# Self attention of a decoder kernel: VectorE sums and takes statistics of tile n + 3 at the end of step n instead of tile n + 2 in its middle

## The chip, the cores and the metric

One Trainium2 chip, one core. The metric is the device time in microseconds of one execution of the whole kernel. The engines are called as in the profile: PE (TensorE matmul) and PEld (its weight loads), DVE (VectorE), ACT (ScalarE), POOL (GpSimd), SP (SyncE).

## The reference

The kernel computes two decoder layers on x of 8 x 256 x 512 floats: a gated linear recurrence, cross attention, a mixture of 8 experts, self attention, channel attention and a mixture of 16 experts, each on a layer norm of x and added to x. The change lies in the self attention alone:

```
mixed = layernorm(x) @ w_qkv.T + b_qkv          # 16 heads of 32
scores = q . k / sqrt(32); scores = where(causal, scores, -10000)
ctx = softmax(scores) . v
x = x + ctx @ w_dense.T + b_dense
```

x is here the sum of the stream and of the two expert results of each token, which the mixture before it has left in memory as rows (`y_rows`), with a weight for each.

## The kernel before, in words

`build` calls the stages one after the other; each ends with a barrier of all engines. `self_attend` (L1117) works on 16 tiles of 128 tokens x 512 channels, all of x in SBUF. Step n attends tile n. Each engine has its own program of 16 steps, and semaphores alone tie them together; `lookahead_pairs` (L70) makes a loop of two steps per turn out of most of them and writes the last ones out.

- **POOL**, written out for all 16 steps (L1395 to L1426). `power` (L1396) makes 1 / sqrt(variance + eps) with two tiny instructions; `gather` (L1402) issues two indirect DMAs that fetch the two expert results of a tile into one of two buffers (`result`), once the sums that read the buffer before are done; L1426 adds the output bias `bd` to the tile (`based`), once the tile's normalized copy is made. In step n it does `power(n + 2)`, `gather(n + 4)`, and the bias of tile n.
- **DVE** (L1348). In step n: three instructions of the softmax on the scores (L1352 copies what the mask lets through, L1357 takes the maximum of each head, L1359 subtracts it), ACT's exponential, then the transposition of the probabilities (L1361), their sums and reciprocals (L1362, L1365), the biases of q and k of tile n + 1 (L1334, L1337), the product of the context with the reciprocals (L1370, `ctx_done`), then `normalize(n + 2)`, the bias of v of tile n + 1 (L1341), and the sum of the tile with the dense product (L1379, `added`). `normalize` (L1308) is two weighted sums of the gathered results into the tile (L1314), the statistics (L1318, L1321), a wait for POOL's `power`, and the normalized tile `xn` (L1323).
- **PE** (L1224). In step n: scores (L1234), q and k of tile n + 1 (L1215), context (L1247), v of tile n + 1 (L1221), transposition of the context (L1256), transposition of `xn` of tile n + 2 (L1205), dense product (L1264). The transposition of `xn` waits for `xn_done`; the dense product, behind it in the queue, waits for ACT's copy of the transposed context (`cT_done`). q of the next step waits for `added` of this one, as it overwrites the same PSUM buffer.
- **ACT** (L1291): the exponential (L1293), the copy of the transposed context (L1297), the copy of the transposed `xn` (L1288).
- **SP** stores tile n when `added` says so (L1196).

The part of DVE's step that the change cuts in two:

```
nc.vector.tensor_tensor(ctx, c_ps, heads(inv), ALU.mult)   # L1370, ctx_done
if n + 2 < STEPS: normalize(n + 2, s)                      # L1314 to L1324
if more: bias_v(n + 1, 1 - s)                              # L1341
dve.wait_ge(based, n + 1); dve.wait_ge(d_full, n + 1)
nc.vector.tensor_tensor(tile(n), tile(n), d_ps[:], ALU.add) # L1379, added
```

Of the kernel before, what the change touches and what calls it, by code (L numbers as in the profile page):

```python
# [69 lines left out]
def lookahead_pairs(eng, steps, step, ahead, alone=0):  # L70


    turns = (steps - ahead) // 2
    for n in range(2 * alone):
        step(n, n % 2)
    with eng.Fori(alone, turns) as k:
        for s in range(2):
            step(2 * k + s, s)
    for n in range(2 * turns, steps):
        step(n, n % 2)  # L80
# [1036 lines left out]
def self_attend(nc, x, y_rows, pos, pos_weights, weights, b_qk, b_v, b_dense, mask_dram, other_dram, ident_dram, x_out):  # L1117
# [9 lines left out]
    STEPS = N // P  # L1127
# [6 lines left out]
    with Stage(nc, "sattn") as st:  # L1134
# [42 lines left out]
        FIRST = 2  # L1177
# [6 lines left out]
        def tile(n):  # L1184
            return x[:, bass.ds(n * D, D)]

        with nc.Block() as block:
# [117 lines left out]

            @block.vector
            def _(dve):
                def normalize(n, s):  # L1308
                    for c in range(TOP):

                        dve.wait_ge(gathered[c][s], 8 * (n - s + 2))
                        if c > 0:
                            dve.wait_ge(x_summed, TOP * n + c)
                        nc.vector.scalar_tensor_tensor(tile(n), result[c][s][:], pos_weights[:, c, bass.ds(n, 1)], tile(n),  # L1314
                                                       ALU.mult, ALU.add).then_inc(x_summed, 1)
                    dve.wait_ge(x_summed, TOP * (n + 1))
                    dve.sem_inc(sums_seen, 1)
                    nc.vector.bn_stats(stats[:], tile(n)).then_inc(stats_done, 1)  # L1318
                    dve.wait_ge(stats_done, n + 1)
                    dve.sem_inc(stats_seen, 1)  # L1320
                    nc.vector.bn_aggr(mean_var[s][:], stats[:]).then_inc(aggr_done, 1)  # L1321
                    dve.wait_ge(rstd_done, n + 1)
                    nc.vector.tensor_scalar(xn[s][:], tile(n), mean_var[s][:, 0:1], rstd[s][:], ALU.subtract,  # L1323
                                            ALU.mult).then_inc(xn_done, 1)  # L1324

                def bias_qk(n, s):
                    def wide(b):
                        return b.unsqueeze(2).to_broadcast([P, DC, P])

                    def chunks(ps):  # L1330
                        return ps[:].rearrange("p (c t) -> p c t", c=DC)

                    dve.wait_ge(q_full, n + 1)
                    nc.vector.scalar_tensor_tensor(q[s][:], chunks(q_ps), SCALE, wide(bq_scaled[:]), ALU.mult,  # L1334
                                                   ALU.add).then_inc(q_done, 1)
                    dve.wait_ge(k_full, n + 1)
                    nc.vector.tensor_tensor(k[s][:], chunks(k_ps), wide(bqk[:, 1]), ALU.add).then_inc(k_done, 1)  # L1337

                def bias_v(n, s):
                    dve.wait_ge(v_full, n + 1)  # L1340
                    nc.vector.tensor_tensor(v[s][:], v_ps[:], bv[:], ALU.add).then_inc(v_done, 1)  # L1341

                def heads(ap):
                    return ap.unsqueeze(2).to_broadcast([P, HEADS, BLK])

                LINKS = 4

                def step(n, s):  # L1348
                    more = not isinstance(n, int) or n + 1 < STEPS
                    dve.wait_ge(s_full, n + 1)  # L1350
                    dve.sem_inc(seen_wait, 1)
                    nc.vector.copy_predicated(  # L1352
                        kept[:].rearrange("p (r m) k -> p r m k", r=HC),
                        seen[:].unsqueeze(1).unsqueeze(1).to_broadcast([P, HC, DC, BLK]),
                        s_ps[:, :, 0:P].rearrange("p r (m k) -> p r m k", m=DC)).then_inc(chain, 1)
                    dve.wait_ge(chain, LINKS * n + 1)
                    nc.vector.tensor_reduce(top[:], kept[:], AX.X, ALU.max).then_inc(chain, 1)  # L1357
                    dve.wait_ge(chain, LINKS * n + 2)
                    nc.vector.tensor_tensor(shifted[:], kept[:], heads(top[:]), ALU.subtract).then_inc(shift_done, 1)  # L1359
                    dve.wait_ge(exp_done, n + 1)  # L1360
                    nc.vector.transpose(probs_t[:], probs[:]).then_inc(pt_done, 1)  # L1361
                    nc.vector.tensor_reduce(total[:], probs[:].rearrange("p (h k) -> p h k", h=HEADS), AX.X,  # L1362
                                            ALU.add).then_inc(chain, 1)
                    dve.wait_ge(chain, LINKS * n + 3)
                    nc.vector.reciprocal(inv[:], total[:]).then_inc(chain, 1)  # L1365
                    dve.wait_ge(chain, LINKS * n + 4)
                    if more:
                        bias_qk(n + 1, 1 - s)
                    dve.wait_ge(c_full, n + 1)
                    nc.vector.tensor_tensor(ctx[:].rearrange("p (h d) -> p h d", h=HEADS),  # L1370
                                            c_ps[:].rearrange("p (h d) -> p h d", h=HEADS),
                                            heads(inv[:]), ALU.mult).then_inc(ctx_done, 1)
                    if not isinstance(n, int) or n + 2 < STEPS:
                        normalize(n + 2, s)
                    if more:
                        bias_v(n + 1, 1 - s)
                    dve.wait_ge(based, n + 1)
                    dve.wait_ge(d_full, n + 1)
                    nc.vector.tensor_tensor(tile(n), tile(n), d_ps[:], ALU.add).then_inc(added, 1)  # L1379

                nc.vector.memset(eps[:], EPS).then_inc(consts, 1)
                nc.vector.memset(minus_half[:], -0.5).then_inc(consts, 1)
                for n in range(FIRST):
                    normalize(n, n)
                dve.wait_ge(loaded, 16 * LOADS)
                nc.vector.tensor_scalar(bq_scaled[:], bqk[:, 0], SCALE, None, ALU.mult).then_inc(consts, 1)
                dve.wait_ge(consts, 3)
                bias_qk(0, 0)
                bias_v(0, 0)
                lookahead_pairs(dve, STEPS, step, 2)  # L1390

            gather_seen = st.sem("gather_seen")

            @block.gpsimd
            def _(pool):  # L1395
                def power(n, s):  # L1396
                    pool.wait_ge(aggr_done, n + 1)
                    nc.gpsimd.tensor_tensor(var_eps[:], mean_var[s][:, 1:2], eps[:], ALU.add).then_inc(eps_added, 1)
                    pool.wait_ge(eps_added, n + 1)
                    nc.gpsimd.tensor_tensor(rstd[s][:], var_eps[:], minus_half[:], ALU.pow).then_inc(rstd_done, 1)  # L1400

                def gather(n):  # L1402

                    if n > 1:
                        pool.wait_ge(x_summed, TOP * (n - 1))
                        pool.sem_inc(gather_seen, 1)
                    for c in range(TOP):
                        pool.indirect_dma_start(result[c][n % 2][:], None, y_rows[:, :],  # L1408
                                                bass.IndirectOffsetOnAxis(ap=pos[:, c, n:n + 1], axis=0)).then_inc(gathered[c][n % 2], 16)

                xn_seen = st.sem("xn_seen")
                for n in range(2):
                    gather(n)
                pool.wait_ge(consts, 2)
                for n in range(FIRST):
                    power(n, n)
                    gather(n + 2)
                pool.wait_ge(loaded, 16 * LOADS)
                for n in range(STEPS):
                    if n + FIRST < STEPS:  # L1420
                        power(n + FIRST, n % 2)
                    if n + 4 < STEPS:
                        gather(n + 4)
                    pool.wait_ge(xn_done, n + 1)
                    pool.sem_inc(xn_seen, 1)
                    nc.gpsimd.tensor_tensor(tile(n), tile(n), bd[:], ALU.add).then_inc(based, 1)  # L1426


def channel_attend(nc, x_in, ctx_in, ctx_t, x):
# [997 lines left out]
```

## Time and profile before

| what | us |
|---|---|
| median of 3 runs (2016.32 to 2018.35) | 2017.03 |
| the profiled execution, its own time | 2018.39 |
| its span, first to last instruction | 2016.7 |
| self attention's 16 steps, first scores to the barrier | 1056.6 to 1361.8 of the span |
| steps 1 to 11, each | 18.87 to 18.94 |

The profile is of one execution; its times run from the first instruction of the span. A row of the order of time gives start, duration, engine, line, operation, output <- inputs and count, and in brackets how long the engine sat idle before it and what ended that. Steps are told by their scores (L1234), which start one each.

### The profile page before, as it was taken

The numbers are of one execution on the slowest core, as the hardware profiler recorded it, in microseconds if no ns is written. First come the engines' busy times: TensorE is split into PE (matmuls) and PEld (weight loads), VectorE is DVE, ScalarE is ACT, GpSimd is POOL, SyncE is SP. The second block draws the span as 40 slices with busy tenths as digits, with TensorE's granted clock in tenths as the row PEclk, the third lists the DMA queues.
The fourth block names the chain that finished last, engine by engine and source line by source line (L and its number), as shares of the span: only waits on it lengthen the run. The fifth ranks groups of instructions, "written<-read, shape, count | busy, mean of one in ns | idle before, by whom it ended". The sixth has DMA issues, their size and how long they took to land. (4 is left out here: it accounts for less than half of the span.)

```text
span 2016.7 us, 38177 instructions
## 1 busy us (share of the span) xinstructions
PE 1759.1 (87%) x13196; PEld 1092.8 (54%) x13196; DVE 972.0 (48%) x1878; ACT 651.2 (32%) x1181; POOL 472.8 (23%) x583
## 2 busy tenths in 40 slices
PE   6994957999999914999969999978979999999987
PEld 5882431222222202888857767743444458888866
DVE  5566977888888534222225555535654211111111
ACT  3561331777777712322211111102221012222211
POOL 1001335244444401510011221100011112233332
PEclk9996985999999966999979999988979999999989
DMA  3014879677886248743121111104251036485652
GB/s 128 12 41 157 267 254 170 119 126 123 133 133 108 34 122 324 229 155 110 42 80 33 47 42 36 37 17 157 94 177 69 21 106 197 105 235 149 168 118 37
DMA packets 139573, 237.35 MB, mean 118 GB/s; under 512 B 24240, under 2 KB 70248, under 8 KB 138848
## 3 DMA queue, kind: packets, MB, share of 16 engines
q1 hardware_dynamic: 98848, 159.00, 30.7%
q0 software_dynamic: 21248, 51.89, 11.0%
q10 hardware_dynamic: 19392, 25.43, 3.5%
q8 instruction: 41, 0.67, 0.1%
q14 instruction: 44, 0.36, 0.1%
HBM read 166.04 MB, written 69.57 MB: 117 GB/s over the span
## 5 line engine op out<-in xcount | busy, mean ns | idle before, releaser
L1964 PEld LDWEIGHTS moe_gu_ps<-moe_xsT,moe_wgu 128*128 128x128 f32 (+1 forms) x3104 | 358.9, 187 | 44.7 <-issue 43.0
L1964 PE MATMUL moe_gu_ps<-moe_xsT,moe_wgu 128*128 128x128 f32 (+1 forms) x3104 | 361.8, 276 | 4.9 <-issue 4.0
L968 DVE TENSOR_REDUCE xatt_neg_max<-xatt_s_ps 128x1 f32<-128x512 f32 x512 | 318.5, 683 | 71.4 <-PE xatt_s_ps L894 71.0
L1027 ACT ACTIVATE xatt_probs<-xatt_s_ps 128x1024 f32<-128x1024 f32 x256 | 251.1, 1020 | 95.1 <-PE xatt_s_ps L911 95.0
L894 PE MATMUL xatt_s_ps<-xatt_k,xatt_q 102*128 102x512 bf16 x512 | 186.8, 406 | 34.4 <-DMA xatt_v<-v_aug 29.7
L2211 DVE TENSOR_TENSOR moe_act_t<-moe_gate,moe_gu_ps 128x128 f32<-128x128 f32 (+1 forms) x194 | 55.4, 287 | 283.5 <-ACT moe_gate L2039 283.5
L1972 PE MATMUL moe_y_ps<-moe_wd,moe_act_t 128*128 128x512 f32 (+1 forms) x388 | 182.4, 601 | 6.6 <-DVE moe_act_t L2211 6.6
L2039 ACT ACTIVATE moe_gate<-moe_gu_ps 128x128 f32<-128x128 f32 (+1 forms) x194 | 53.7, 277 | 389.7 <-PE moe_gu_ps L1964 389.6
L911 PE MATMUL xatt_s_ps<-xatt_q,xatt_k 105*128 105x512 bf16 x512 | 153.3, 382 | 0.8 <-ACT xatt_probs L1027 0.2
L894 PEld LDWEIGHTS xatt_s_ps<-xatt_k,xatt_q 102*128 102x128 bf16 x512 | 40.9, 98 | 197.1 <-DVE xatt_neg_max L968 116.2
L903 PE MATMUL xatt_out_ps<-xatt_probs,xatt_v 128*32 128x512 f32 x1024 | 136.4, 604 | 0.7 <-ACT xatt_probs L1027 0.7
L2262 POOL DMA_INDIRECT moe_ring<-moe_xn,moe_slot_token x92 | 88.8, 965 | 183.3 <-ACT moe_xs L2028 54.1
L1972 PEld LDWEIGHTS moe_y_ps<-moe_wd,moe_act_t 128*128 128x128 f32 (+1 forms) x388 | 68.6, 193 | 64.1 <-issue 38.9
L2275 POOL DMA_INDIRECT out<-moe_y,moe_slot_row x32 | 50.7, 1585 | 176.3 <-DVE moe_y L2219 86.7
L2219 DVE TENSOR_SCALAR moe_y<-moe_y_ps,moe_slot_weight 128x512 f32 x40 | 30.0, 750 | 119.8 <-PE moe_y_ps L1972 97.8
L1914 PE MATMUL moe_gu_ps<-moe_ring,moe_wgu 128*128 128x512 f32 (+1 forms) x192 | 85.0, 602 | 1.2 <-ACTq L2013 1.2
L911 PEld LDWEIGHTS xatt_s_ps<-xatt_q,xatt_k 105*128 105x128 bf16 x512 | 48.7, 99 | 64.2 <-ACT xatt_probs L1027 13.4
L1872 PE MATMUL moe_y_ps<-moe_ident,moe_ring 128*128 128x128 f32 x128 | 23.7, 346 | 51.7 <-DMA moe_rw<-in_moe_router 40.1
L1512 PE MATMUL cattn_s_ps<-cattn_xn,cattn_src 128*128 128x512 f32 x128 | 57.8, 606 | 12.2 <-DMA cattn_src<-in_ctx 12.2
L1408 POOL DMA_INDIRECT sattn_result<-y_rows,attn_pos x32 | 34.0, 1061 | 134.3 <-POOLq L53 126.4
L1215 PE MATMUL sattn_q_ps<-sattn_xT,attn_wq 128*128 128x128 f32 x512 | 63.9, 285 | 0.9 <-ACT sattn_xT L1288 0.9
L2028 ACT ACTIVATE moe_xs<-moe_ring 128x512 f32 (+1 forms) x81 | 50.3, 621 | 37.5 <-POOLq L2267 26.3
(262 smaller groups left out, 2461.0 us busy)
## 6 DMA issues: line engine op xcount, KB each, us to landing
moe_wd<-in_moe_w_down SPq DMA_DIRECT2D x24, 512.0 KB, 7.4
moe_wgu<-in_moe_w_gate SPq DMA_DIRECT2D x16, 704.0 KB, 4.7
moe_wgu<-in_moe_w_up SPq DMA_DIRECT2D x16, 704.0 KB, 6.9
y_rows<-moe_y SPq DMA_DIRECT2D x37, 256.0 KB, 2.3
v_aug<-xproj_v_out POOLq DMA_DIRECT2D x8, 1024.0 KB, 5.9
xatt_v<-v_aug SPq DMA_DIRECT2D x32, 256.0 KB
moe_xn<-moe_ring ACTq DMA_DIRECT2D x8, 1024.0 KB, 7.2
k_parts<-xproj_part ACTq DMA_DIRECT2D x16, 384.0 KB, 6.6
```

The lines of the kernel that those rows point to most:

```text
L894: nc.tensor.matmul(s1_ps[:, s1_bank(g, job)], q[slot][0:MAX_ROW, h, t * P:(t + 1) * P], k[slot][0:MAX_ROW, h, :], start=True, stop=True).t ...
L903: mm = nc.tensor.matmul(out_ps[at, :], v[slot][:, t, at], probs[:, 2 * (t % 2) + h // 2, h % 2], start=(t == 0), stop=(t == S_TILES - 1), ...
L911: mm = nc.tensor.matmul(s2_ps[:, pair, r], k[slot][0:DEPTH, h, t * P:(t + 1) * P], q[slot][:, h, :], start=True, stop=True)
L968: nc.vector.tensor_reduce(neg_max[g % 2][:, j:j + 1], s1_ps[:, bank], AX.X, ALU.max, negate=True).then_inc(max_done, 1)
L1027: nc.scalar.activation(probs[:, u % 4], s2_ps[:, u % 2], ACT.Exp).then_inc(exp_done, 1)
L1215: mm = nc.tensor.matmul(out[:, m * P:(m + 1) * P], w[:, c, m * P:(m + 1) * P], xT[s][:, c], start=(c == 0), stop=(c == DC - 1))
L1512: mm = nc.tensor.matmul(s_ps[:, e], src[s][:, c, e * P:(e + 1) * P], xn[s][:, c], start=(c == 0), stop=(c == CC - 1))
L1914: mm = nc.tensor.matmul(gu_ps[0:size, 2 * (m % 2) + g], sgu[:, g, c, at:at + size], xT[:, c, b * BLK:(b + 1) * BLK], start=(c == 0), stop= ...
L1964: mm = nc.tensor.matmul(gu_ps[0:size, m, g * P:(g + 1) * P], wgu[s][:, g, c, at:at + size], xsT[:, c], start=(c == 0), stop=(c == DC - 1))
L1972: mm = nc.tensor.matmul(y_ps[:, 0], act_t[0:size, m], wd[s][0:size, m], start=(m == 0), stop=(m == FT - 1))
L2211: nc.vector.tensor_tensor(act_t[0:size, m], gate[0:size, m], gu_ps[0:size, m, P:2 * P], ALU.mult).then_inc(act_done, 1)
L2262: pool.indirect_dma_start(ring[:, at:at + D], None, xn_rows[:, :], bass.IndirectOffsetOnAxis(ap=slot_token[:, n:n + 1], axis=0)).then_inc( ...
```

## The change

`normalize` is cut in two. Its first part, `prepare` (two sums of the gathered results, statistics), is done for tile n + 3 at the end of step n, after the bias of v and ahead of the last sum of the step; `prepare(2)` is done once before step 0. What remains of `normalize` (the wait for POOL's `power`, and `xn` of tile n + 2) stays behind the product of the context. On POOL, the bias of tile n now comes ahead of `power(n + 3)` and `gather(n + 5)`, with `power(2)` and `gather(4)` put before the loop, so that the order of POOL's instructions is what it was. DVE's program now writes out the last 4 steps, not 2.

```diff
-                def normalize(n, s):
+                def prepare(n, s):
                     for c in range(TOP):
                         dve.wait_ge(gathered[c][s], 8 * (n - s + 2))
...
                     nc.vector.bn_aggr(mean_var[s][:], stats[:]).then_inc(aggr_done, 1)
+
+                def normalize(n, s):
                     dve.wait_ge(rstd_done, n + 1)
                     nc.vector.tensor_scalar(xn[s][:], tile(n), mean_var[s][:, 0:1], rstd[s][:], ALU.subtract,
                                             ALU.mult).then_inc(xn_done, 1)
...
                         normalize(n + 2, s)
                     if more:
                         bias_v(n + 1, 1 - s)
+                    if not isinstance(n, int) or n + 3 < STEPS:
+                        prepare(n + 3, 1 - s)
                     dve.wait_ge(based, n + 1)
                     dve.wait_ge(d_full, n + 1)
...
-                for n in range(FIRST):
-                    normalize(n, n)
+                prepare(0, 0)
+                normalize(0, 0)
+                prepare(1, 1)
+                normalize(1, 1)
...
                 bias_v(0, 0)
-                lookahead_pairs(dve, STEPS, step, 2)
+                prepare(2, 0)
+                lookahead_pairs(dve, STEPS, step, 4)
...
-                for n in range(FIRST):
-                    power(n, n)
+                for n in range(FIRST + 1):
+                    power(n, n % 2)
                     gather(n + 2)
                 pool.wait_ge(loaded, 16 * LOADS)
                 for n in range(STEPS):
-                    if n + FIRST < STEPS:
-                        power(n + FIRST, n % 2)
-                    if n + 4 < STEPS:
-                        gather(n + 4)
                     pool.wait_ge(xn_done, n + 1)
                     pool.sem_inc(xn_seen, 1)
                     nc.gpsimd.tensor_tensor(tile(n), tile(n), bd[:], ALU.add).then_inc(based, 1)
+                    if n + 3 < STEPS:
+                        power(n + 3, (n + 1) % 2)
+                    if n + 5 < STEPS:
+                        gather(n + 5)
```

## Rows read from the trace of the kernel before

**Rows 1.** The head of the page: the span.
```profile
span 2016.7 us, 38177 instructions
```
**Rows 2.** Stretches of steps 5, 14 and 15: busy us (count) by engine, PEclk, DMA.
```profile
1151.24:1170.12 18.88, 17.94 (x346) 13.33 (x345) 9.83 (x16) 3.48 (x10) 4.23 (x5) 1.00 0.13 42
1323.07:1341.49 18.42, 17.55 (x342) 12.94 (x341) 7.09 (x11) 1.42 (x5) 0.00 (x0) 1.00 0.05 16
1341.49:1361.77 20.28, 10.08 (x269) 5.93 (x268) 5.70 (x9) 1.42 (x5) 0.00 (x0) 0.75 0.08 28
```
**Rows 3.** Who waited for whom, 1076 to 1322: us in total, times, longest.
```profile
PE sattn_xT_ps L1205 <- DVE sattn_xn L1323: 14.3, 13, 1.9
```
**Rows 4.** PE in order of time: step 0, step 5, step 14, step 15.
```profile
1056.63 1.29 PE L1234 MATMUL sattn_s_ps<-sattn_k,sattn_q 32*32 32x32 f32 x128
...
1164.55 0.60 PE L1256 MATMUL sattn_k_ps<-sattn_ident,sattn_ctx 128*128 128x128 f32 x4
1166.09 0.66 PE L1205 MATMUL sattn_xT_ps<-sattn_ident,sattn_xn 128*128 128x128 f32 x4 [0.94 <-DVE sattn_xn L1323]
1166.59 3.60 PE L1264 MATMUL sattn_q_ps<-attn_wd,sattn_ctxT 128*128 128x512 f32 x8
...
1323.07 1.29 PE L1234 MATMUL sattn_s_ps<-sattn_k,sattn_q 32*32 32x32 f32 x128
1336.38 0.60 PE L1256 MATMUL sattn_k_ps<-sattn_ident,sattn_ctx 128*128 128x128 f32 x4
1337.86 3.70 PE L1264 MATMUL sattn_q_ps<-attn_wd,sattn_ctxT 128*128 128x512 f32 x8 [0.88 <-ACT sattn_ctxT L1297]
1341.49 1.29 PE L1234 MATMUL sattn_s_ps<-sattn_k,sattn_q 32*32 32x32 f32 x128
1346.61 1.93 PE L1247 MATMUL sattn_xT_ps<-sattn_v,sattn_probs_t 32*32 32x32 f32 x128 [3.84 <-issue]
...
1351.41 5.75 PE L1264 MATMUL sattn_q_ps<-attn_wd,sattn_ctxT 128*128 128x512 f32 x8 [0.87 <-ACT sattn_ctxT L1297]
```
**Rows 5.** DVE in order of time, step 5: from the context to the bias of v.
```profile
1161.13 0.69 DVE L1370 TENSOR_TENSOR sattn_ctx<-sattn_xT_ps,sattn_inv 128x512 f32<-128x512 f32 x1 [0.53 <-PE sattn_xT_ps L1247]
1161.73 0.74 DVE L1314 SCALAR_TENSOR_TENSOR attn_x<-sattn_result,attn_pos_weights,attn_x 128x512 f32 x1
...
1164.37 0.18 DVE L1321 BATCH_NORM_AGGREGATE sattn_mean_var<-sattn_stats 128x2 f32<-128x6 f32 x1
...
1165.49 0.55 DVE L1323 TENSOR_SCALAR sattn_xn<-attn_x,sattn_mean_var,sattn_rstd 128x512 f32 x1 [0.94 <-POOL sattn_rstd L1400]
```
**Rows 6.** DVE in order of time, end of step 14.
```profile
1336.58 0.69 DVE L1341 TENSOR_TENSOR sattn_v<-sattn_v_ps,sattn_bv 128x512 f32<-128x512 f32 x1 [2.93 <-PE sattn_v_ps L1221]
...
1341.66 0.69 DVE L1379 TENSOR_TENSOR attn_x<-attn_x,sattn_q_ps 128x512 f32<-128x512 f32 x1 [4.39 <-PE sattn_q_ps L1264]
```
**Rows 7.** DVE and PE in order of time, step 0.
```profile
1056.74 0.69 DVE L1341 TENSOR_TENSOR sattn_v<-sattn_v_ps,sattn_bv 128x512 f32<-128x512 f32 x1 [3.18 <-PE sattn_v_ps L1221]
...
1058.08 0.73 DVE L1352 COPY_PREDICATED sattn_kept<-sattn_seen,sattn_s_ps 128x512 f32<-128x512 int32 x1 [0.64 <-PE sattn_s_ps L1234]
...
1060.95 0.71 DVE L1361 STREAM_TRANSPOSE sattn_probs_t<-sattn_probs 128x512 f32<-128x512 f32 x1 [0.70 <-ACT sattn_probs L1293]
...
1065.19 1.29 PE L1247 MATMUL sattn_xT_ps<-sattn_v,sattn_probs_t 32*32 32x32 f32 x128
1065.30 0.69 DVE L1337 TENSOR_TENSOR sattn_k<-sattn_k_ps,sattn_bqk 128x512 f32<-128x512 f32 x1 [1.97 <-PE sattn_k_ps L1215]
```
**Rows 8.** POOL's bias of the tile in steps 5 and 13, DVE beside it.
```profile
1168.19 1.27 POOL L1426 TENSOR_TENSOR attn_x<-attn_x,sattn_bd 128x512 f32<-128x512 f32 x1
...
1317.45 3.91 POOL L1426 TENSOR_TENSOR attn_x<-attn_x,sattn_bd 128x512 f32<-128x512 f32 x3
1317.52 1.48 DVE L1323 TENSOR_SCALAR sattn_xn<-attn_x,sattn_mean_var,sattn_rstd 128x512 f32 x1 [0.93 <-POOL sattn_rstd L1400]
```
**Rows 9.** One tile: the gathers of the results, issue to landing.
```profile
DMA to landing us min/median/max: 3.3/3.6/6.9
```

## The prediction, made before the change was run

> **What bounds it now.** I read from the whole to the step: the head of the page, the stretches, the list of waits, then one step in order of time. The span is 2016.7 us [rows 1]; the profiled execution took 2018.39, so 1.7 lie around the span. In the stretches of the steps [rows 2] PE is busy for 17.94 of the 18.88 us of step 5, at a granted clock of 1.00: PE sets the pace, and what can be gained is the 0.94 that it stands still. The list of waits names that 0.94: the transposition of `xn` (L1205) waited for DVE 13 times, 14.3 us in all [rows 3]. The order of time shows where it lies [rows 4]: in step 5 the context's transposition starts at 1164.55, that of `xn` only at 1166.09, and the dense product right behind it at 1166.59. DVE's side of it [rows 5]: the context is done at 1161.82, then DVE does the sums and statistics from 1161.73 to 1164.55, waits 0.94 for POOL's `power`, and has `xn` at 1166.04. So `xn` is late by a chain that the change takes out of this place.
>
> The wait of 0.94 is not what can be won, since the dense product waits for something else too: ACT's copy of the transposed context. Step 14 shows this alone, as it has no `xn` left to make: its dense product starts 1.48 us after the context's transposition (1336.38 to 1337.86), after 0.88 us of waiting for ACT [rows 4]; in step 5 it is 2.04 us. That is what is late next.
>
> **The change, part by part.**
>
> *The sums and statistics leave the place behind the context.* `xn` of tile n + 2 then follows the context directly: `power` for it ran a step earlier, and `xn` takes 0.55, so it is done some 0.6 us after the context, near 1162.4 on step 5's scale, 2 us ahead of the context's transposition. PE no longer waits for it. The four transpositions of `xn` go into the 0.88 us in which PE waits for ACT: they put off the dense product by 0.50 in step 5 (1166.09 to 1166.59), so 0.38 is left over. A step then takes what step 14 takes, 18.42 [rows 2]. Fourteen steps, 0 to 13, have an `xn` to make; they run from 1056.63 to 1323.07 [rows 4], 266.44 us. Fourteen times 18.42 is 257.88. **The gain is 8.56 us.** Some 2 of it lie in steps 12 and 13: there no gather follows `power`, POOL's bias of the tile runs beside `xn`, and `xn` takes 1.48 where it took 0.55 in step 5 [rows 5, 8]. The change ends that meeting, since `power` and the bias run long before `xn`. Bounds: if the transpositions found no room at all beside ACT's copy, each step would lose 0.50 and 7.0 of the 8.56 would go; if the dense product keeps the 3.60 of step 5 against step 14's 3.70, 14 times 0.10, 1.4, comes on top. I take step 14 as it is, as nearest to the new step.
>
> *The same work comes at the end of step n.* From the first sum to the end of the statistics it takes 2.82 us (1161.73 to 1164.55) [rows 5]: the bias of v moves forward to when v is ready, and then DVE has only to wait for the dense product. In step 14 that wait is 4.39 us (bias of v to 1337.27, last sum from 1341.66) [rows 6]. 2.82 goes into 4.39, with 1.5 to spare: cost 0. Queued behind it are the last sum, the softmax of the next step, and through `added` PE's next q and SP's store. If the cover went, what lies over 4.39 would be paid in every step. The waits for the gathers add nothing: a gather lands 3.3 to 6.9 us after its issue [rows 9], and that of tile n + 5 is issued as soon as the buffer is read at the end of step n, two steps ahead of its use.
>
> *`prepare(2)` before step 0.* DVE's bias of v ends at 1057.43 and the softmax started at 1058.08 [rows 7]; 2.82 us put in between move the softmax to about 1060.3, 2.2 later. The transposed probabilities are then ready at 1063.9, not 1061.66, and PE wants them for the context at 1065.19: 1.3 to spare. The bias of k, which waited 1.97 for PE, comes 0.3 late at most, ahead of the context's end. Cost 0; with the cover gone 2.2, once.
>
> *POOL.* The order of its instructions is unchanged; `power`, the two gathers and the bias of the next tile start when the statistics end. In step 5 the bias started 3.64 us and ended 4.91 us after the statistics (1164.55; 1168.19 and 1.27) [rows 5, 8]. It will lie at the step's seam, beside the next softmax, and its tile is wanted a whole step later: cost 0. How far DVE and POOL hinder each other there is a rival below.
>
> *DVE's last four steps written out.* Step 14 was written out before and took less than step 5 [rows 2], so 0; as an upper bound I set the 0.46 between those two for each of the two steps more, 0.9.
>
> *Clock.* Steps run at 1.00, the upper level of 2.4 GHz; step 15 falls to 0.75 on average after PE stood still for 3.84 us, and its context and dense product take 1.93 and 5.75 where step 0 and step 14 have 1.29 and 3.70 [rows 2, 4, 7]: 2.7 us. Steps 14 and 15 are not touched, so I take 0, but where the clock falls may shift: 2.7 either way.
>
> **Sum.** Span 2016.7 - 8.56 = 2008.1, profiled execution 2018.39 - 8.56 = 2009.8. The median of the runs, 2017.03, lies 1.36 under the profiled execution, so the forecast for it is **2008.5**.
>
> **Rivals.**
>
> 1. *The whole wait goes.* All 14 waits for `xn` (14.3 in 13, near 15.4 with step 0) would give 2001.6. Against it: the 0.88 for ACT in step 14, which is there without any `xn`. Chance 0.
>
> 2. *The transpositions do not fit.* PE does its queue in order: if ACT's copy comes later than in step 14, or the transpositions longer than 0.50 hold up the dense product, up to 7.0 goes: 2015.5 at worst, 2012 at half. For it: only 0.38 is left over. Against: ACT has nothing else to do then. Chance 0.09, half of it within 0.2% of before.
>
> 3. *The softmax meets POOL: slower.* The place is the seam. On step 14's scale `prepare` would end at 1340.1, so POOL works until 1345.0; the softmax starts 1.45 after the scores, as in step 0 [rows 7], so near 1342.9. Up to 2.1 us of it lie beside POOL. What a meeting can cost is in the trace: `xn` took 1.48 beside POOL's bias, not 0.55 [rows 5, 8], and a whole bias is 1.27. If each of the four DVE instructions up to the transposed probabilities waited out 1.27, that were 5.1 us a step. The probabilities have 3.53 to spare (1061.66 to 1065.19) [rows 7], so 1.55 would reach PE in 14 steps: 21.7, less 8.56, so 2030 and slower. It decides at 4.1 us of delay a step: 3.53 plus 8.56 / 14. Against it: DVE waiting for POOL to the very end of its work would lose 2.1, which is under 3.53. Chance 0.04. The Trainium skill (SBUF — State Buffer, "Who interferes with whom") has a rule that speaks for the meeting: a DVE instruction with two SBUF inputs contends with a GpSimd instruction that reads SBUF, and whoever comes second waits for the other's whole instruction. By that rule the subtraction L1359 would wait for the end of POOL's bias, about 0.6 us a step, which the 3.53 hide, and the time would be the forecast's. The row of `xn` beside the bias is of that kind, though `xn` has one SBUF tensor.
>
> 4. *It doesn't change the pace.* PE's queue could wait for something that the trace of before hides behind `xn`, with steps of 18.8 still, and only the meeting in steps 12 and 13 ends: 2 us, 2015. Chance 0.05, most of it within 0.2%.
>
> **How the numbers follow.** A measurement of this kernel tells about 0.2%, 4.0 us, from no change. The forecast (steps near 18.4) has 0.82, rivals 2 to 4 the other 0.18. Faster by over 0.2%: 0.82, half of rival 2 and a tenth of rival 4, 0.87; within 0.2%: what is left of these two, 0.09; slower: rival 3, 0.04. The range: the clock's 2.7, half the spread of the runs shown, 1.0, and the 0.5 by which the pace of step 14 may be off over 14 steps (0.04 each) on either side of 2008.5 give 2004.3 to 2012.7; the 1.4 for the dense product below, the 0.9 for written-out steps and the 2.2 before step 0 lie inside, and so does the better half of rival 2.
>
> **What would show it.** Right: in the steps' stretches 18.4 us with the same 17.9 busy; `xn` directly behind the context at 0.55 us, in all 14 steps; the wait of PE for `xn` gone from the list, and in its place a wait of the dense product for ACT of 0.2 to 0.4; the last sum still ending a wait for PE, of about 1.5 us; the bias of k still waiting for PE. Wrong: steps over 18.6; a last sum that starts well after the dense product's end; the context's product (L1247) waiting for the transposed probabilities; a DVE softmax longer than 0.73, 0.69 and 0.69 by more than 3.5 together; or a stage that is shorter by 8 us while the later stages are longer by as much.

## The result and the profile after

Twelve runs of each kernel, side by side: 2015.53 us after (2010.95 to 2018.46), 2018.83 before (2015.92 to 2022.57), a ratio of 0.9981 with an interval of 0.9972 to 0.9989. By that ratio the change takes 3.8 us (2.2 to 5.7) off where 8.5 were forecast, and the median lies above the range. The profiled execution took 2015.33 us, with this span on the head of the page:

```profile
span 2013.6 us, 38174 instructions
```

From the scores of step 0 to those of step 15 it is 1336.27 - 1054.07 = 282.20 us, against 1341.49 - 1056.63 = 284.86 before [rows 4]: 2.66 less, not 8.56. So the missing 5.9 is inside the steps. Steps 12 and 13, which took 19.81 and 19.80 before, take 18.42 each, 2.77 less together; step 0 takes 18.42 and not 19.03, 0.61 less; steps 1 to 11 are no shorter, but 0.72 longer together. Steps 5, 12 and 14 of the changed kernel, in the view of stretches (length, then busy us and count of PE, PEld, DVE, ACT and POOL, granted clock, DMA share, GB/s), answer to [rows 2]:

```profile
1148.32:1167.27 18.95, 18.42 (x345) 13.60 (x345) 9.84 (x16) 3.38 (x10) 3.98 (x6) 1.00 0.13 42
1281.01:1299.43 18.42, 17.98 (x346) 13.37 (x345) 9.84 (x16) 2.10 (x9) 1.64 (x4) 1.00 0.04 15
1317.85:1336.27 18.42, 17.55 (x342) 12.94 (x341) 7.10 (x11) 1.41 (x5) 0.00 (x0) 1.00 0.05 16
```

Step 12, which has an `xn` to make, takes the 18.42 of step 14, as forecast. Step 5 takes 18.95, but not because PE waits: it stands still for 0.53 in step 5 as against 0.44 in step 12, and is busy for 18.42 as against 17.98. The same instructions take longer. PE in order of time shows which; it answers to [rows 4] (the scores of steps 0, 5, 6, 12, 13 and 15, and the end of step 5):

```profile
1054.07 1.29 PE L1234 MATMUL sattn_s_ps<-sattn_k,sattn_q 32*32 32x32 f32 x128
...
1148.32 1.82 PE L1234 MATMUL sattn_s_ps<-sattn_k,sattn_q 32*32 32x32 f32 x128
...
1162.16 0.60 PE L1256 MATMUL sattn_k_ps<-sattn_ident,sattn_ctx 128*128 128x128 f32 x4
1162.60 0.60 PE L1205 MATMUL sattn_xT_ps<-sattn_ident,sattn_xn 128*128 128x128 f32 x4
1163.64 3.70 PE L1264 MATMUL sattn_q_ps<-attn_wd,sattn_ctxT 128*128 128x512 f32 x8 [0.44 <-ACT sattn_ctxT L1297]
1167.27 1.81 PE L1234 MATMUL sattn_s_ps<-sattn_k,sattn_q 32*32 32x32 f32 x128
...
1281.01 1.29 PE L1234 MATMUL sattn_s_ps<-sattn_k,sattn_q 32*32 32x32 f32 x128
...
1299.43 1.29 PE L1234 MATMUL sattn_s_ps<-sattn_k,sattn_q 32*32 32x32 f32 x128
...
1336.27 1.29 PE L1234 MATMUL sattn_s_ps<-sattn_k,sattn_q 32*32 32x32 f32 x128
```

The end of the step is what the forecast drew: the context's transposition, `xn`'s right behind it with no wait, then the dense product 1.48 after the first of them, after 0.44 of waiting for ACT. The scores are not: 128 products of 32x32 take 1.29 in steps 0 and 12 to 15, and 1.81 to 1.83 in steps 1 to 11. Eleven times 0.53 is 5.8, the part of the gain that is missing. Steps 1 to 11 are just those that begin with a gather. What else goes on there, at the scores of step 6 (PEld, POOL and DVE in order of time):

```profile
1166.90 1.00 POOL L1416 DMA_INDIRECT sattn_result<-y_rows,attn_pos  x1 [0.18 <-issue]
1167.27 1.38 PEld L1234 LDWEIGHTS sattn_s_ps<-sattn_k,sattn_q 32*32 32x32 f32 x126 [0.76 <-issue]
...
1167.56 0.69 DVE L1384 TENSOR_TENSOR attn_x<-attn_x,sattn_q_ps 128x512 f32 x1 [1.76 <-PE sattn_q_ps L1264]
1168.21 0.95 POOL L1416 DMA_INDIRECT sattn_result<-y_rows,attn_pos  x1 [0.30 <-issue]
1168.84 0.13 PEld L1234 LDWEIGHTS sattn_s_ps<-sattn_k,sattn_q 32*32 32x32 f32 x2 [0.19 <-issue]
...
1169.26 0.74 DVE L1355 COPY_PREDICATED sattn_kept<-sattn_seen,sattn_s_ps 128x512 f32<-128x512 int32 x1 [1.01 <-PE sattn_s_ps L1234]
```

POOL makes the two indirect DMAs of the gather from 0.37 ahead of the scores until 0.08 behind their end. Before, it made them beside `xn` and the dense product: they follow `power`, whose end let `xn` start at 1165.49 in step 5 [rows 5], and end ahead of the bias at 1168.19 [rows 8]. The releaser of the gap ahead of the last two weight loads is "issue": no semaphore held them. The stretches of 0.1 us, for the scores' instructions alone (PE, PEld), show where the stream stops (behind the counts stand the granted clock, the DMA share and GB/s):

```profile
1168.00:1168.10 0.10, 0.10 (x36) 0.10 (x24) 1.00 0.00 0
1168.10:1168.20 0.10, 0.10 (x27) 0.10 (x14) 1.00 0.00 0
1168.20:1168.30 0.10, 0.10 (x15) 0.03 (x2) 1.00 0.00 0
...
1168.50:1168.60 0.10, 0.10 (x25) 0.10 (x18) 1.00 0.00 0
1168.60:1168.70 0.10, 0.10 (x18) 0.05 (x6) 1.00 2.60 328
1168.70:1168.80 0.10, 0.07 (x6) 0.00 (x0) 1.00 1.71 205
```

The weight loads, one ahead of each product, fall from 0.10 to 0.03 us of the slice in which the second indirect DMA begins (1168.21) and to nothing at 1168.70, at a granted clock of 1.00 throughout. Record by record, over the eleven steps, no new load starts for 0.21 to 0.23 us some 0.84 after the scores' start, and for 0.28 to 0.30 us at some 1.27. Counted from the start of the first indirect DMA that is 1.21 and 1.65, and from the start of the second 0.08 ahead and 0.34 behind. At the later stop the data of the first begin to move as well: the DMA share is 0 up to 1168.60 and 2.60 in the slice behind it.

The list of waits from 1072 to 1282 (total us, times, longest) answers to [rows 3]; the row `PE ... <- DVE xn` is gone from it:

```profile
DVE sattn_k L1340 <- PE sattn_k_ps L1215: 21.9, 11, 2.0
DVE attn_x L1384 <- PE sattn_q_ps L1264: 21.2, 12, 1.8
...
PE sattn_q_ps L1264 <- ACT sattn_ctxT L1297: 4.8, 11, 0.4
```

The last sum (L1384) and the bias of k (L1340) still end waits for PE, so DVE has slack in both places.

### The profile page after: what moved, and what is told of

Its sections match the earlier page's. It is cut to its first block and busy times, and to the rows that moved or that the text cites. A ratio compares the mean times of both kernels' runs of the same rounds, so it can differ in the third digit from the quotient of the medians.

```text
span 2013.6 us, 38174 instructions
## 1 busy us (share of the span) xinstructions
PE 1765.1 (88%) x13196; PEld 1096.8 (54%) x13196; DVE 970.2 (48%) x1878; ACT 649.2 (32%) x1181; POOL 470.0 (23%) x583
## 5 line engine op out<-in xcount | busy, mean ns | idle before, releaser
L1264 PE MATMUL sattn_q_ps<-attn_wd,sattn_ctxT 128*128 128x512 f32 x128 | 62.2, 630 | 7.9 <-ACT sattn_ctxT L1297 7.9
L1215 PE MATMUL sattn_q_ps<-sattn_xT,attn_wq 128*128 128x128 f32 x512 | 63.1, 283 | 0.9 <-ACT sattn_xT L1288 0.9
```

The source lines that it names most:

```text
L1215: mm = nc.tensor.matmul(out[:, m * P:(m + 1) * P], w[:, c, m * P:(m + 1) * P], xT[s][:, c], start=(c == 0), stop=(c == DC - 1))
L1264: mm = nc.tensor.matmul(d_ps[:], ctxT[:, c], wd[:, c], start=(c == 0), stop=(c == DC - 1))
```

## The experiments

The theory, A in the expectations: while POOL makes indirect DMAs, PE's stream of small instructions stops, and the change has moved that work from beside long products to beside the scores. Rivals: what slows the scores is the data that the gathers move, or DMA issuing on POOL as such, or something else that the change put at the seam. The kernel is the changed one unless "before" is said.

**1. The gather later.** It waits for the next step's `xn`; all of DVE's order stays.

```diff
                     if n + 5 < STEPS:
+                        pool.wait_ge(xn_done, n + 4)
+                        pool.sem_inc(xn_seen, 1)
                         gather(n + 5)
```

> The changed kernel, with one wait more on POOL: gather(n + 5) is held until xn of step n + 1 is made, so that its two indirect DMAs run beside v and the dense product, as in the kernel before, and not beside the scores. Theory A (the gathers beside the scores hold up the scores' 128 small products, 1.81 us instead of 1.29 in 11 steps, 0.53 each): scores 1.29 in all steps, steps 1 to 11 at 18.42, self attention 5.8 us shorter than in the changed kernel and 8.5 shorter than before, so near 2010 where before has 2018. Theory B (something else of the new order slows the scores: the sums and statistics beside the dense product, or POOL's bias and SP's store at the seam): scores still 1.81, steps still 18.95, time as the changed kernel.

Measured: 2006.93 us, a ratio of 0.9949 (0.9936 to 0.9963) to before, faster than both kernels. PE, POOL and DVE around step 5's end, in order of time:

```profile
1157.53 0.54 DVE L1326 TENSOR_SCALAR sattn_xn<-attn_x,sattn_mean_var,sattn_rstd 128x512 f32 x1
...
1160.28 0.96 POOL L1416 DMA_INDIRECT sattn_result<-y_rows,attn_pos  x1 [0.30 <-issue]
...
1161.15 1.95 DVE L1315 SCALAR_TENSOR_TENSOR attn_x<-sattn_result,attn_pos_weights,attn_x 128x512 f32 x1
1161.26 1.28 POOL L1430 TENSOR_TENSOR attn_x<-attn_x,sattn_bd 128x512 f32<-128x512 f32 x1
...
1165.45 1.29 PE L1234 MATMUL sattn_s_ps<-sattn_k,sattn_q 32*32 32x32 f32 x128
...
1165.74 0.69 DVE L1384 TENSOR_TENSOR attn_x<-attn_x,sattn_q_ps 128x512 f32 x1 [0.56 <-PE sattn_q_ps L1264]
```

The scores take 1.29 in all steps, the steps 18.41 to 18.42 (step 0: 18.47), and from the scores of step 0 to those of step 15 it is 276.30, which is 8.56 less than before: the forecast's term to the hundredth. The gather now lies beside v, whose product takes 3.70 as ever, and beside the two transpositions behind it. It isn't free of cost elsewhere: a sum on DVE takes 1.95 instead of 0.74 beside POOL's bias, but the last sum still has 0.56 in hand.

**2. Before, with the gather put at the scores.** Two idle sums on POOL were to carry it there.

```diff
+        idle = [st.sb(f"idle{i}", [P, D]) for i in range(2)]
...
-                    if n + 4 < STEPS:
-                        gather(n + 4)
                     pool.wait_ge(xn_done, n + 1)
                     pool.sem_inc(xn_seen, 1)
                     nc.gpsimd.tensor_tensor(tile(n), tile(n), bd[:], ALU.add).then_inc(based, 1)
+                    if n + 4 < STEPS:
+                        for i in range(2):
+                            nc.gpsimd.tensor_tensor(idle[i][:], bd[:], bd[:], ALU.add)
+                        gather(n + 4)
```

> The kernel before, with POOL's order in a step turned to power, bias of the tile, two idle sums of 128 x 512, gather, so that the indirect DMAs start some 4 us later, at the start of the scores. Nothing of DVE's order changes. Theory A: the scores take about 1.8 us in the steps with a gather, steps near 19.4 instead of 18.88, the time about 6 us above the kernel before. Theory B: scores 1.29, time as before.

Measured: 2033.23 us, a ratio of 1.0073 (1.0057 to 1.0088). It missed its aim and says nothing of A: the indirect DMAs started 2.02 and 0.72 us ahead of the scores, which took 1.29. What it paid for was another meeting, that of POOL's bias with `xn` in every step (1.48 instead of 0.55), and steps of 19.83; in three steps of 21.5 the clock fell too (0.92 on average), after PE had stood still for 1.89.

**3. No indirect DMA, the same bytes.** All gathers become plain DMAs on SP's queue, which fetch rows in order.

```diff
+                def fetch(n):
+                    if n > 1:
+                        sp.wait_ge(rstd_done, n - 1)
+                    for c in range(TOP):
+                        sp.dma_start(result[c][n % 2][:],
+                                     y_rows[(TOP * n + c) * P:(TOP * n + c + 1) * P, :]).then_inc(gathered[c][n % 2], 16)
...
-                        gather(n + 5)
```

> The changed kernel, with every gather replaced by two plain DMAs of the same size on SP's queue, issued when POOL's power is done, so at the same point; they fetch rows in order, not by index, so the results that are added are those of other tokens. Theory A1 (it is POOL's making of the indirect DMAs that holds up PE): scores 1.29, steps 18.42. Theory A2 (it is the data that the gathers move, 0.5 MB a step): scores near 1.8 still, steps near 18.95. Theory B: 1.8 as well.

Measured, PE and SP's queue at the scores of step 6 in order of time:

```profile
1167.19 0.80 SPq L1198 DMA_DIRECT2D sattn_result<-y_rows  x2
1167.74 1.29 PE L1245 MATMUL sattn_s_ps<-sattn_k,sattn_q 32*32 32x32 f32 x128
```

The scores take 1.29, the steps 18.41 to 18.42. As many bytes, issued at the same place by another engine, leave PE alone. (Its whole time, 2026.95, can't be compared: later stages get other data.)

**4. The same indirect DMAs, a 32nd of the bytes.** Those of the loop fetch 16 of 512 channels.

```diff
-                        pool.indirect_dma_start(result[c][n % 2][:], None, y_rows[:, :],
+                        pool.indirect_dma_start(result[c][n % 2][:, 0:cols], None, y_rows.rearrange("r (a k) -> (r a) k", k=cols),
...
-                        gather(n + 5)
+                        gather(n + 5, 16)
```

> The changed kernel, with the indirect DMAs of the loop fetching 16 channels of a row instead of 512 (of rows other than the right ones; the sums use what stands in the buffer for the rest). The same number of rows is indexed at the same time, a 32nd of the data is moved. Theory A1 (POOL's making of the indirect DMAs): scores near 1.8, steps near 18.95 still. Theory A2 (the data): scores 1.29 and steps 18.42.

Measured, PE and POOL at the scores of step 6:

```profile
1166.09 1.00 POOL L1416 DMA_INDIRECT sattn_result<-y_rows,attn_pos  x1 [0.19 <-issue]
...
1166.46 1.82 PE L1234 MATMUL sattn_s_ps<-sattn_k,sattn_q 32*32 32x32 f32 x128
...
1167.39 0.95 POOL L1416 DMA_INDIRECT sattn_result<-y_rows,attn_pos  x1 [0.30 <-issue]
```

The scores take 1.82 to 1.83 in the steps with a gather, and those steps 18.95: nothing is gained. POOL's instruction is as long as with all channels, and so is the cost to PE. The number of bytes moved is out as the cause. (Its whole time, 2010.19 in one run, can't be compared, as the later stages get other data.)

**5. One of the two later.** The first stays, the second waits for the next step's `xn`.

```diff
-                        gather(n + 5)
+                        gather(n + 5, [0])
+                        pool.wait_ge(xn_done, n + 4)
+                        pool.sem_inc(xn_seen, 1)
+                        gather(n + 5, [1])
```

> The changed kernel, with the first of the two indirect DMAs of a gather left where the change puts it (it starts 0.37 us before the scores) and only the second held until xn of the next step is made. In the changed kernel the scores' weight loads stop for 0.21 us some 0.85 after the scores' start and for 0.29 us some 1.27 after it, that is 0.1 ahead of the second indirect DMA's start and 0.3 behind it. Theory A1a (the stops belong to the making of the second indirect DMA): scores 1.29, steps 18.42. Theory A1b (they are what follows the first one: its descriptors or its transfer getting under way, 1.2 to 1.9 us after its start): scores 1.81 still, steps 18.95.

Measured, PE, PEld and POOL in one step:

```profile
1165.26 1.00 POOL L1416 DMA_INDIRECT sattn_result<-y_rows,attn_pos  x1 [0.19 <-issue]
1165.63 1.18 PEld L1234 LDWEIGHTS sattn_s_ps<-sattn_k,sattn_q 32*32 32x32 f32 x128 [0.76 <-issue]
1165.63 1.29 PE L1234 MATMUL sattn_s_ps<-sattn_k,sattn_q 32*32 32x32 f32 x128
...
1177.57 0.95 POOL L1416 DMA_INDIRECT sattn_result<-y_rows,attn_pos  x1 [11.31 <-DVE sattn_xn L1326]
```

The first alone, 0.37 ahead of the scores as in the changed kernel, costs nothing: 1.29 and steps of 18.42, and 2008.0 us in its one run. The earlier of the two stops would lie 1.21 after the first's start, at 1166.47, amid the scores' loads, and is gone: it needs the second. For the later one this run tells less. It would lie 1.65 after the first's start, at 1166.91, and the scores' loads end at 1166.81, so that it may belong to the second, or to the first's data beginning to move. Whether the first stops PE too, 0.34 after its own start, isn't told either, as that is 0.03 ahead of the scores, at the end of the dense product.

**6. Before, aimed better.** Bias and gather are held behind `xn`, so that the bias doesn't meet it; none of the change's DVE order is in this kernel.

```diff
+        idle = [st.sb(f"idle{i}", [P, D]) for i in range(2)]
...
-                    if n + 4 < STEPS:
-                        gather(n + 4)
-                    pool.wait_ge(xn_done, n + 1)
+                        pool.wait_ge(xn_done, n + 3)
+                    else:
+                        pool.wait_ge(xn_done, n + 1)
                     pool.sem_inc(xn_seen, 1)
                     nc.gpsimd.tensor_tensor(tile(n), tile(n), bd[:], ALU.add).then_inc(based, 1)
+                    if n + 4 < STEPS:
+                        for i in range(2):
+                            nc.gpsimd.tensor_tensor(idle[i][:], bd[:], bd[:], ALU.add)
+                        gather(n + 4)
```

> The kernel before, with POOL's bias of the tile and its gather held behind xn and put off by two idle sums of 128 x 512, so that the first indirect DMA starts 0.1 to 0.5 us before the scores, as in the changed kernel, and xn meets nothing on POOL. Theory A (an indirect DMA that POOL makes beside the scores holds them up, whatever DVE does): scores about 1.8 in the steps with a gather behind them, steps near 19.4 instead of 18.88, 5 to 6 us slower than before over 11 steps. Theory B (the slow scores belong to the new order on DVE): scores 1.29, time as before.

Measured: 2022.88 us against 2016.74; the ratio is 1.0024 (1.0014 to 1.0034), by which it is slower by 4.8. PE, PEld and POOL in order of time:

```profile
1174.43 0.99 POOL L1409 DMA_INDIRECT sattn_result<-y_rows,attn_pos  x1 [0.16 <-issue]
1174.90 1.27 PEld L1235 LDWEIGHTS sattn_s_ps<-sattn_k,sattn_q 32*32 32x32 f32 x112 [0.76 <-issue]
1174.91 1.83 PE L1235 MATMUL sattn_s_ps<-sattn_k,sattn_q 32*32 32x32 f32 x128
...
1175.72 0.96 POOL L1409 DMA_INDIRECT sattn_result<-y_rows,attn_pos  x1 [0.30 <-issue]
1176.37 0.25 PEld L1235 LDWEIGHTS sattn_s_ps<-sattn_k,sattn_q 32*32 32x32 f32 x16 [0.19 <-issue]
```

The scores take 1.82 to 1.83 in the twelve steps with a gather, steps 1 to 12. These are 19.41 to 19.44 long; before, all but step 12 took 18.87 to 18.94. Twelve times 0.55 is 6.6; some 1.9 came back in steps 12 and 13, where the bias no longer meets `xn`. From the scores of step 0 to those of step 15 it is 4.51 longer than before. So the cost follows the gather and needs nothing else of the change.

**7. The gather at the context.** It waits for the bias of the next step's q, and the block of small products beside it is then the context's.

```diff
                     if n + 5 < STEPS:
+                        pool.wait_ge(q_done, n + 3)
+                        pool.sem_inc(xn_seen, 1)
                         gather(n + 5)
```

> The changed kernel, with the gather held until the bias of q in the next step is done, so that its first indirect DMA starts about 1 us before the context's products (L1247, 128 small products like the scores) and the second 0.3 behind their start. Theory A (indirect DMAs hold up any such block of small products): scores 1.29, but the context 1.6 to 1.8 us instead of 1.29, steps between 18.7 and 18.95. Theory C (the scores alone are sensitive, by something at the seam of the steps): scores 1.29 and context 1.29, steps 18.42.

Measured, PE and POOL in order of time:

```profile
1177.17 1.00 POOL L1416 DMA_INDIRECT sattn_result<-y_rows,attn_pos  x1 [8.19 <-DVE sattn_q L1337]
...
1178.10 1.70 PE L1247 MATMUL sattn_xT_ps<-sattn_v,sattn_probs_t 32*32 32x32 f32 x128
...
1178.47 0.95 POOL L1416 DMA_INDIRECT sattn_result<-y_rows,attn_pos  x1 [0.30 <-issue]
```

The scores are back at 1.29, and the context's products take 1.61 to 1.71 where they took 1.29. The stop of 0.29 is there again, at the same distance of 0.34 from the second DMA's start. The earlier stop is not, though its moment, too, lies amid the context's loads, 0.19 to 0.29 after their start: every other step has one of 0.11 to 0.12 close behind that moment, the rest none. Why isn't shown. The k products of 128x128 (L1215) beside the first DMA go on as ever, 3.74 for the 32 as in the changed kernel. The steps take 18.74 to 18.85, and the whole 2015.34 us in its one run: the cost moves with the gather to another block.

**8. DMAs on POOL, without an index.** The gathers of the loop become two plain DMAs issued by POOL, which fetch rows in order.

```diff
-                        gather(n + 5)
+                        pool.wait_ge(x_summed, TOP * (n + 4))
+                        pool.sem_inc(gather_seen, 1)
+                        for c in range(TOP):
+                            pool.dma_start(result[c][(n + 5) % 2][:],
+                                           y_rows[(TOP * n + c) * P:(TOP * n + c + 1) * P, :]).then_inc(gathered[c][(n + 5) % 2], 16)
```

> The changed kernel, with the two indirect DMAs of a gather in the loop replaced by two plain DMAs of the same size, issued by POOL at the same place; they fetch rows in order, not by index, so the results that are added are those of other tokens. With plain DMAs on SP's queue the scores took 1.29. Theory A-any (whatever DMA POOL itself makes stops PE's small products): scores between 1.5 and 1.8 us, steps between 18.6 and 18.95. Theory A-indirect (only the indexed ones do): scores 1.29, steps 18.42.

Measured, PE and POOL in order of time:

```profile
1163.26 1.12 POOL L1437 DMA_DIRECT2D sattn_result<-y_rows  x2
1163.85 1.29 PE L1234 MATMUL sattn_s_ps<-sattn_k,sattn_q 32*32 32x32 f32 x128
```

The scores take 1.29, and the steps 18.41 to 18.42: these plain DMAs of POOL's don't stop PE. One reserve: these instructions are shorter, and the second starts 0.03 ahead of the scores and ends 0.53 into them, where the changed kernel's starts 0.94 into them. So the moment of the earlier stop comes ahead of the scores here, and only that of the later one amid them. (1991.97 us in its one run, which can't be compared, as the later stages get other data.)

Experiments 1 and 3 to 8 leave one cause: the gather's two indirect DMAs, made one behind the other on POOL, stop PE's stream of small instructions where such a block lies beside them. The earlier stop needs the second of the two; whether the later one comes with the making of the second or with the first's data beginning to move isn't told, as no run has either alone beside small products at that moment. By what path the gather reaches PE stays open: no view shows an instruction of PE that waits for it, and "issue" is all that stands at the gap.

## Why the prediction missed, point by point

- **What bounds it, and the size of the wait**: held. PE set the pace, the wait for `xn` went, and ACT's copy was late next: 0.44 left over where 0.38 was reckoned, the dense product at 3.70 as in step 14 and not 3.60.
- **The gain of 8.56**: held as a term. Steps 0 and 12 to 14 of the changed kernel have the pace of step 14, and experiment 1 gives 8.56 in the stage once the gather is out of the way. `xn` takes 0.54 in all steps, those without a gather too.
- **The same work at the end of step n, cost 0**: held. The last sum still waits for PE, 1.76 where about 1.5 was reckoned.
- **`prepare(2)` and the steps written out, cost 0**: held. The bias of k waits 2.0 as before; steps 12 and 13, now written out, take 18.42.
- **POOL, cost 0: this is the step that failed.** It said that POOL's work "will lie at the step's seam, beside the next softmax" and weighed it against DVE alone, and against the use of its tile. `power`, bias and gathers were counted as things that can be late; that a gather could slow an engine that waits for nothing of it wasn't weighed. What the gathers came to lie beside, PE's scores, was not in the forecast or in any rival. The term was 0 and measured 0.53 a step in eleven steps, 5.8 us; 5.9 came back in the stage when experiment 1 moved the gather away. With that term in it, the forecast for the profiled execution (2009.8) would be 2015.6; it took 2015.33.
- **The clock**: inside its bound. In step 15 PE again stands still for 3.85; the dense product takes 6.70, not 5.75 [rows 4], at a clock of 0.72 on average over the step. The first scores came 2.56 us earlier than before, and most of that is given back in step 15 and behind it: outside steps 0 to 14 the two spans differ by 0.4 us.
- **The rivals**: the mechanism of none of them happened. Rival 4 named nearly the time that came, 2015, with steps of 18.8 still and a gain in steps 12 and 13 alone. But its reason was a hidden wait of PE's queue, and in step 5 PE waits less than before, 0.53 and not 0.94, and is busy for longer. That its number is near is luck. The softmax didn't meet POOL's bias to its harm: with the bias at 1169.18 to 1170.46, the copy took 0.74 and the maximum 0.69. The rule that the forecast cited from the Trainium skill (SBUF — State Buffer, "Who interferes with whom") was not put to the proof at this place: the subtraction started at 1170.75, behind the bias's end. The sum of experiment 1, 1.95 us beside the bias of 1.28 and 0.74 without it, agrees with it in size; in order it isn't told, as the sum is the one that lasts longer though by the rows it began first, at 1161.15 against 1161.26. The same section of the Trainium skill says that only the ports shared by DVE and GpSimd make engines contend, and: "PE and ACT never wait on anyone." POOL's bias beside the scores of step 12, which take 1.29, agrees. The scores of 1.81 beside the indirect DMAs show that PE can lose time to work of POOL's all the same; whether a port of SBUF has a part in that isn't shown.

What would have shown the miss ahead of the run is not in the rows of before: there the gathers lay beside dense products of 128x512, which took 3.60 with them (step 5) and 3.70 without (step 14) [rows 4].

## What to carry to other kernels

When an edit moves when an engine issues something, list what every other engine runs at the new place, those too that wait for nothing of it, and give each pair that no trace shows side by side a bound that isn't nothing. Keep indirect DMAs away from blocks of many small matmuls, and lay them beside long ones: holding this gather back until the next step's `xn` took the result from 3.8 us to some 10 (7 to 13) off the time of before. A step that is longer with the same waits but more busy time on the engine that sets the pace asks for a comparison of its groups, one by one, with the same group in a step that kept its length.

## What the runs showed of the hardware that had not been expected

- Two indirect DMAs made one behind the other on POOL stop PE's stream of 32x32 products twice, for 0.21 to 0.23 us shortly ahead of the second's start (about 0.08) and for 0.28 to 0.30 us some 0.34 after it; 128 products then take 1.81 to 1.83 instead of 1.29, at an unchanged granted clock of 1.00. Beside the context's products of experiment 7 only the later of the two stops came whole, and they took 1.61 to 1.71. Products of 128x512 beside them take no longer (3.60 and 3.70), nor do those of 128x128 beside the first (3.74).
- It doesn't hang on the bytes (512 or 16 channels: 1.82 both), nor on DMAs as such (plain ones from SP or POOL: 1.29), and the first of the two alone, begun 0.37 ahead of the scores, does nothing to them (1.29).
- POOL's instruction for an indirect DMA beside the scores takes 0.95 to 1.00 whether it fetches 512 channels (the changed kernel) or 16 (experiment 4).
